# Two edge-sum stages: VectorE's window places read once per step, a run of neighbouring table columns at a time, without the runtime bounds check

## The edit

A helper `read_places` sorts the wanted places of a table row, splits them into runs of neighbours and reads each run with one call for VectorE, with the runtime bounds check left out (the plain `value_load` has it). `Sums.read_bases` is called once at a step's start for all of its groups (and `LateAdjacency.read_bases` with it, in layer 1); `Adjacency.read_bases` is called behind the step's first one-hot, for all its units. The adds take their register from the table that was so read. The tables, the adds, their order and the waits are as before.

```diff
--- before.py
+++ after.py
@@ -600,6 +600,17 @@
         def when(eng, flag):
             return eng.If(eng.value_load(flag[0:1, 0:1], min_val=0, max_val=1) > 0)
 
+        def read_places(row, wanted, most):
+
+            values = {}
+            for _, run in groupby(enumerate(sorted(wanted)), lambda at: at[1] - at[0]):
+                run = [place for _, place in run]
+                _, loaded = nc.values_load_multi_w_load_instructions(
+                    row[0:1, run[0]:run[-1] + 1], engines=[mybir.EngineType.DVE], min_val=0, max_val=most,
+                    skip_runtime_bounds_check_because="order_flag is only set where every window was found to lie inside its table")
+                values.update(zip(run, loaded))
+            return values
+
         def tile_of(t3, t):
 
             return t3[:, ds(t, 1), :].rearrange("p a d -> p (a d)")
@@ -820,15 +831,12 @@
                     rel_tab[:, self.plan.sequence[o], :].unsqueeze(2).to_broadcast([P, GC, w]),
                     ALU.is_equal).then_inc(self.hot_ready, 1)
 
-            def hot_and_add(self, dve, o):
-
-                self.hot(dve, o + 2)
-                if o >= 1:
-                    self.add(dve, o - 1)
+            def read_bases(self, before):
+
+                self.bases = read_places(base_row, [self.plan.sequence[o - 1] for o in before if o >= 1], NPAD)
 
             def add(self, dve, o):
-                g = self.plan.sequence[o]
-                base = dve.value_load(base_row[0:1, g:g + 1], min_val=0, max_val=NPAD)
+                base = self.bases[self.plan.sequence[o]]
                 dve.wait_ge(self.summed, o + 1)
                 if o >= 1:
                     dve.wait_ge(self.added, o)
@@ -846,7 +854,6 @@
 
             def __init__(self, tag, c):
                 self.hot_rows = sb(tag + "adj_hot", [P, HOTS, 2, P + AW], BF16, c)
-                self.bases = {}
                 self.banks = [pb(f"{tag}ps_adj{b}", [P, 512], c) for b in range(2)]
                 self.ps = self.banks[0]
                 self.cleared, self.squared, self.hot_ready, self.counted, self.added, self.passed, self.joined = (
@@ -889,12 +896,15 @@
                                             start=True, stop=True)
                 last.then_inc(self.counted, 1)
 
-            def read_base(self, dve, v, j):
+            def places_of(self, v):
                 g, k = self.tiles_of(v)
-                self.bases[v, j] = dve.value_load(adj_base[0:1, g, k + j:k + j + 1], min_val=0, max_val=DW)
+                return g * GC + k, g * GC + k + 1
+
+            def read_bases(self, units):
+                self.bases = read_places(adj_base[:].rearrange("a g c -> a (g c)"), [place for v in units for place in self.places_of(v)], DW)
 
             def add(self, dve, v):
-                bases = [self.bases.pop((v, j)) for j in range(2)]
+                bases = [self.bases[place] for place in self.places_of(v)]
                 dve.wait_ge(self.counted, v + 1)
                 if v == 0:
                     dve.wait_ge(self.cleared, 1)
@@ -999,12 +1008,11 @@
                 nc.tensor.matmul(self.ps[v % 2][:, 0:MW], self.hot_rows[:, v % HOTS, 0:P], self.hot_rows[:, v % HOTS, P:P + MW],
                                  start=True, stop=True).then_inc(self.counted, 1)
 
-            def read_base(self, dve, v):
-                g, k = self.tile_of_unit(v)
-                self.bases[v] = dve.value_load(adj_base[0:1, g, k:k + 1], min_val=0, max_val=MORE_W)
+            def read_bases(self, units):
+                self.bases = read_places(adj_base[:].rearrange("a g c -> a (g c)"), [DENSE_GROUPS * GC + v for v in units], MORE_W)
 
             def add(self, dve, v):
-                base = self.bases.pop(v)
+                base = self.bases[DENSE_GROUPS * GC + v]
                 dve.wait_ge(self.counted, v + 1)
                 if v == 0:
                     dve.wait_ge(self.cleared, 1)
@@ -1308,23 +1316,25 @@
                     def group(q):
                         if more and parts(groups_of(u), q) and joined_by(u, q):
                             dve.wait_ge(more.joined, joined_by(u, q))
-                        if adjacency:
-                            for v in parts(units_of(u), q):
-                                adjacency.read_base(dve, v, 0)
+                        if q == 0:
+                            sums.read_bases([*groups_of(u), *([sums.groups] if u == plan.sum_steps else [])])
+                            if more:
+                                more.read_bases(late_units_of(u))
                         for o in parts(groups_of(u), q):
-                            sums.hot_and_add(dve, o)
+                            sums.hot(dve, o + 2)
+                            if q == 0 and adjacency:
+                                adjacency.read_bases(units_of(u))
+                            if o >= 1:
+                                sums.add(dve, o - 1)
                         if u == plan.sum_steps and q == 0:
                             sums.add(dve, sums.groups - 1)
                         if adjacency:
-                            for v in parts(units_of(u), q):
-                                adjacency.read_base(dve, v, 1)
                             for v in parts(units_of(u), q):
                                 adjacency.add(dve, v)
                             for i in parts(pieces_of(u), q):
                                 adjacency.join(dve, i, sums.added, groups_added(u, q))
                         else:
                             for v in parts(late_units_of(u), q):
-                                more.read_base(dve, v)
                                 more.low(dve, v + HOTS - 1)
                                 more.add(dve, v)
                             for n in late_join_at(u, q):
```

## The program it belongs to

```python
# x: [3125, 256]; src, dst: [50000], sorted by dst; edges: [50000, 64]
def layer0_gnn(nodes, edges, src, dst, ...):
    messages = concatenate([nodes[src], edges], -1) @ W_message
    agg = segment_sum(messages, dst, 3125)
    h = layer_norm(relu(agg) + nodes)
    return layer_norm(nodes + relu_mlp_skip(h, W, b))

def layer1_gnn(feat, W_self, W_neigh, src, dst):
    h_sparse = maxk(feat @ W_neigh, 32)
    summed = segment_sum(h_sparse[src], dst, 3125)
    deg = segment_sum(ones(50000), dst, 3125)
    return feat @ W_self + summed / maximum(deg, 1)[:, None]

x = x + layer0_gnn(layernorm(x), ...)
x = x + layer0_ffn(layernorm(x), ...)   # 16 experts, best 2
x = x + layer1_gnn(layernorm(x), ...)
x = x + layer1_ffn(layernorm(x), ...)   # 8 experts, best 2
```

## Where the time went without the edit

| | |
|---|---|
| Time, median of 3 runs | 1418.13 us (1416.08 to 1420.53) |
| Profiled execution: its own time, span | 1423.27 us, 1421.5 us |
| PE busy | 1095.9 us (77%) |
| PEld busy | 932.3 us (66%) |
| DVE busy | 736.3 us (52%) |
| ACT busy | 624.6 us (44%) |
| POOL busy | 750.7 us (53%) |
| Granted TensorE clock, mean | 0.877 |
| Layer 0 gathers, POOL line 785 | x260, 253.7 us, 976 ns each |
| Layer 1 gathers, POOL line 785 | x188, 181.4 us, 965 ns each |

### One profiled run, no edit

The page is one execution under the profiler, slowest core; times in us unless marked ns, Lnnn a source line. Parts: engine busy times, 40 slices in busy tenths (PEclk is TensorE's granted clock), DMA queues, the critical chain, the costliest instruction groups (busy, mean ns, idle before and its releaser), DMA issues. The chain is left out here.

```text
span 1421.5 us, 27181 instructions
## 1 busy us (share of the span) xinstructions
PE 1095.9 (77%) x7129; PEld 932.3 (66%) x7130; DVE 736.3 (52%) x2453; ACT 624.6 (44%) x1765; POOL 750.7 (53%) x841
## 2 busy tenths in 40 slices
PE   1389899889997379999993777748889887298870
PEld 1378888879996269999991333337767776297660
DVE  7256777776577711111114899845665244733335
ACT  4667666652233324444443555447652012244330
POOL 6677777776500052222215677357767771167770
PEclk9999999999999589999996899965599895589995
DMA  6655555554400379999992222153333342423238
GB/s 196 170 149 150 139 143 144 149 146 128 125 12 19 114 243 350 354 345 358 342 316 91 76 89 87 43 168 108 109 95 116 115 122 66 158 88 98 95 97 275
DMA packets 186770, 220.02 MB, mean 155 GB/s; under 512 B 69103, under 2 KB 148503, under 8 KB 186382
## 3 DMA queue, kind: packets, MB, share of 16 engines
q1 hardware_dynamic: 148240, 125.81, 27.5%
q0 software_dynamic: 32352, 87.30, 20.8%
q10 hardware_dynamic: 6046, 5.40, 1.3%
HBM read 187.33 MB, written 32.19 MB: 154 GB/s over the span
## 5 line engine op out<-in xcount | busy, mean ns | idle before, releaser
L785 POOL DMA_INDIRECT O0G<-n_rows,src_tab x260 | 253.7, 976 | 97.7 <-issue 87.8
L785 POOL DMA_INDIRECT O1G<-sparse_rows,src_tab x188 | 181.4, 965 | 74.2 <-issue 62.1
L804 PE MATMUL O0ps_sums<-O0OH,O0G 128*128 128x80 f32 x1040 | 134.9, 286 | 14.9 <-DVE sumT L840 13.9
L804 PEld LDWEIGHTS O0ps_sums<-O0OH,O0G 128*128 128x128 f32 x1040 | 129.3, 202 | 22.6 <-issue 11.7
L2028 POOL DMA_INDIRECT e0xs<-token_rows,e0idx x60 | 56.7, 945 | 160.1 <-ACT e0idx L2117 156.0
L2168 DVE TENSOR_TENSOR e0ys<-e0ps_y,NR 128x256 f32<-128x256 f32 x64 | 27.2, 425 | 215.5 <-PE e0ps_y L2087 215.5
L804 PEld LDWEIGHTS O1ps_sums<-O1OH,O1G 128*128 128x128 f32 x752 | 117.1, 242 | 21.0 <-issue 18.4
L804 PE MATMUL O1ps_sums<-O1OH,O1G 128*128 128x80 f32 x752 | 118.1, 325 | 15.8 <-issue 11.6
L2073 PE MATMUL e0ps_h<-e0xT,e0W 128*128 128x128 f32 x1024 | 126.4, 277 | 0.9 <-ACT e0xT L2123 0.9
L2073 PEld LDWEIGHTS e0ps_h<-e0xT,e0W 128*128 128x128 f32 x1024 | 120.9, 194 | 1.5 <-issue 1.5
L2087 PE MATMUL e0ps_y<-e0W,e0hidT 128*128 128x256 f32 x512 | 120.9, 379 | 0.0
(11 more groups left out here) (383 smaller groups left out, 2524.8 us busy)
## 6 DMA issues: line engine op xcount, KB each, us to landing
e0W<-in_L_ffn_w SPq DMA_DIRECT2D x128, 512.0 KB, 5.9
O0EA<-in_edge_attr SPq DMA_DIRECT2D x97, 128.0 KB, 2.7
expert_out<-e0ys SPq DMA_DIRECT2D x64, 128.0 KB, 5.2
O0G<-n_rows,src_tab POOLq DMA_INDIRECT x260
e1W_all<-in_L_ffn_w SPq DMA_DIRECT2D x16, 256.0 KB, 5.5
n_rows<-NR SPq DMA_DIRECT2D x5, 640.0 KB
token_rows<-O0N SPq DMA_DIRECT2D x25, 128.0 KB, 2.7
m0own<-token_rows SPq DMA_DIRECT2D x25, 128.0 KB, 2.2
```

The costliest lines, as they stand in the source:

```text
L785: pool.indirect_dma_start(out=self.G[:, s, k, :], out_offset=None, in_=self.rows_dram, in_offset=bass.IndirectOffsetOnAxis(ap=src_tab[:, g ...
L804: last = nc.tensor.matmul(self.ps[o % 2][0:rows.shape[1], half * P:half * P + WINDOW], rows, self.OH[:, h, k, 0:WINDOW], start=(k == 0), s ...
```

## Timing with the edit

The kernel now needs 1.3% less time.

The changed kernel takes 1399.80 us (median of 4 runs, 1398.95 to 1402.64) against 1418.27 us for the kernel before on the same chips; the ratio is 0.9866, 95% interval 0.9846 to 0.9886. That is 18.5 us or 1.3% faster. Run again beside two of the experiments it gave 0.9853 (0.9831 to 0.9875). The experiments ran on different chips, each with the kernel before beside it, whose median there was 1420.5 to 1423.0 us; so they are compared by their ratios to it.

What follows compares the result with a forecast made beforehand. In layer 0 GpSimd's gathers and TensorE, held back partly by VectorE, were taken as near their limit together. About 10 us from layer 0 and 2 us from layer 1 gave 1418 - 12 = 1406 us, range 1390 to 1419 us.

Steps and rivals of the forecast that it cites:

- the gain of layer 0: Layer 0: removing register reads and checks before VectorE's adds gains half of TensorE's 20.6 us of waits, about 10 us.
- the gathers' pace allows little more than the lag: Layer 0: TensorE's 19.5 us lag behind the last gather leaves room for about 10 us; gathers forbid much more.
- The 2 us for layer 1: Layer 1: VectorE idles 13.2 us before one-hots, TensorE waits 12.6 us for adds; only 2 us taken as gained.
- The rival named: Reads gathered at a step's start delay the one-hot; 1 us net in each of 22 steps gives about 1440 us; slower 0.10.
- the net: At step starts, the longer reads' cost is more likely small against the twelve or so single reads replaced; faster 0.70.

## Looking back

### Why the prediction was right, and where its size was off

**The direction and the place were right.** 1406 us was forecast, 12 us less than before, with a range of 1390 to 1419 us; 1399.8 us was measured, 18.5 us less. The reason given was that in layer 0 TensorE ran behind the gathers because it waited for VectorE's adds, and that VectorE was held up by its register reads, since every add needs its column in a register. Two facts bear this out. Leaving out one gather in four of the old kernel's layer 0 changed nothing (1425.3 us, 1.0006 of before), so the gathers did not pace it. And the change confined to layer 0 gave all of the gain (0.986), confined to layer 1 none (0.9994). A better clock is not the cause: from the first gather of layer 0 to the last product on gathered rows TensorE's granted clock was 0.96 before and 0.96 after.

**The main cause is the bounds check.** A read with its check took 303 + 190 + 23 = 516 ns of VectorE's sequencer (509 ns where the check took 183 ns). The old kernel with only the check left out, all 349 reads still single and in their old places, took 1396.9 us, 0.982 of before (0.9785 to 0.9855); that is 1.8%, at least the whole of what the change gave (0.9866). The reason is seen where a read stands between a one-hot and the add behind it. In the old kernel, from VectorE's timeline (start, duration, idle time before in brackets):

```profile
256.55 0.49 DVE L818 TENSOR_TENSOR O0OH<-iota_w,rel_tab 128x320 f32<-128x320 f32 x1
257.38 0.41 DVE L840 TENSOR_TENSOR sumT<-sumT,O0ps_sums 128x240 f32 x1 [0.33 <-issue]
```

and with the check alone left out:

```profile
253.86 0.48 DVE L824 TENSOR_TENSOR O0OH<-iota_w,rel_tab 128x320 f32<-128x320 f32 x1
254.27 0.41 DVE L846 TENSOR_TENSOR sumT<-sumT,O0ps_sums 128x240 f32 x1
```

The sequencer reads while the engine still works. In the old kernel the load starts with the one-hot, at 256.6 us, and the last instruction of its check starts at 257.1 us, when the one-hot is over; without checks the sequencer is ahead, and the load starts at 253.7 us, before the one-hot does. So a read costs only what sticks out behind the instruction before it. Where that is short, a read without a check sticks out too: behind an add of 0.18 us the same kernel idles 0.35 us.

```profile
251.49 0.18 DVE L846 TENSOR_TENSOR sumT<-sumT,O0ps_sums 65x32 f32 x1
252.02 0.85 DVE L911 TENSOR_TENSOR adj<-adj,O0ps_adj 128x200 f32 x2 [0.35 <-issue]
```

Such pieces are few: from 100 to 330 us VectorE's idle time before its adds that no other engine ended is 6.9 us there, and 34.5 us in the old kernel. Two more versions agree. Taking away all 108 us of unchecked loads gave 1392.3 us (0.9804, an interval of 0.9766 to 0.9842 that holds the 0.982), and packing them into 89 aligned loads of 31 us gave 0.9825, no difference.

**The term that was mis-sized is the gain of layer 0.** Half of TensorE's 20.6 us of waits for VectorE's adds between 100 and 330 us was taken as gained, about 10 us; the half was a choice, with no row behind it. In the changed kernel that wait is 3.3 us, so 17.3 us went, and TensorE took on 11.6 us of waits for gathers instead, since it had caught up. Layer 0's last product on gathered rows came 19.4 us earlier, close to the 18.5 us of the whole. TensorE's idle time from the first gather to that product explains 11.3 us of this (48.7 us before, 37.4 us after). The other 8.1 us is busy time of the same 2617 matmuls, 310.2 us before and 302.1 us after, for which the prediction had no term. The runs do not show its cause, and part of it may be chance: the kernel changed in layer 1 alone, whose layer 0 is the old one, took 304.7 us, at a granted clock of 0.98.

**That the gathers' pace allows little more than the lag held by luck.** The prediction counted on the 19.5 us by which TensorE was behind the last gather, and took the gathers' 1.30 us from one to the next as their own pace. But in the old kernel GpSimd waited 9.9 us for TensorE to free a slot (in the row below and 0.6 us on its other products), so that pace was partly VectorE's too. After the change it waits 1.6 us, the last gather starts 8.8 us earlier, and the lag falls by 10.6 us, to 8.9 us; the two together are the 19.4 us. Leaving out one gather in four now brings a further 1.5%, where it brought nothing before.

```profile
POOL O0G L785 <- PE O0ps_sums L804: 9.3, 6, 3.4
```

**The 2 us for layer 1 were not there.** They were taken because VectorE idled before the count one-hots and TensorE waited for its adds there too. From its first gather to its last product on gathered rows layer 1 took 252.9 us before and 253.4 us after. The idle time before the count one-hots (13.2 us in 130 us) went, but a read of six or seven columns, up to 1.6 us long, and one or two short ones now stand before the first one-hot of a step, and VectorE idled 15.8 us there. With single unchecked reads left in place the same stretch took 248.1 and 246.1 us in two profiles, against 253.4 and 251.8 us in two of the changed kernel, so the gain existed and the new place of the reads gave it back.

**The rival named was real, and the net was judged rightly.** It was that reads gathered at a step's start hold up the one-hot. With one read for each place there, the kernel took 1423.2 us (1.0034), all of the gain lost, and with the check kept 1473.1 us (1.0369). In the changed kernel, reading by runs shortens the block enough that only some 4 us are lost: 1402.1 us beside 1397.5 us for unchecked reads in place, in one comparison on one chip, with intervals (0.9831 to 0.9875, 0.98 to 0.9838) that just touch. What was wrong is the view of which part helps: the prediction counted reads, checks and places as one saving, and the runs are not the saving.

What stays open: whether reads by runs at a step's start lose those 4 us in layer 1 alone. The profiles of that one comparison say so, since layer 0 from its first gather to its last such product takes 336.4 us in the changed kernel and 335.9 us with unchecked reads in place, and layer 1's stretch 251.8 us and 246.1 us; but no run mixed the two forms. The cause of the shorter busy time of layer 0's matmuls is open too.

### What to carry to other kernels

Look at a sequencer's own rows for the load and its check when an engine idles on issue before instructions with a computed address. Here a read that the sequencer made behind an instruction longer than itself was free (303 ns behind a one-hot of 480 ns), a read of 516 ns there was not, and neither was one of 303 ns behind an add of 180 ns. So make the single read fit before collecting reads into a block, which takes away what hides them. If reads are to be collected, collect whole blocks of four columns that start at a multiple of four: such a load took 337 to 361 ns in 86 of 89 cases, little more than that of one column (303 ns). When an engine looks like the limit, take a quarter of its work away: here this showed that the gathers did not pace the kernel before and partly pace it after, which no busy share told. Look at the granted clock beside it, since that may move too (0.96 to 1.00 here).

### What the runs showed of the hardware

The time of a load of neighbouring columns into registers depends on where it starts. In the changed kernel's trace a load of one column took 306 to 320 ns, of two 520 to 547 ns, of three 739 to 760 ns, of four that start off a multiple of four 964 ns or more: about 215 ns for each further column. But four columns that start at a multiple of four took 349 to 354 ns and eight 596 to 616 ns. Six took 0.83 us from a multiple of four and 1.40 to 1.42 us from elsewhere, seven 1.05 to 1.07 us and 1.62 to 1.63 us. From a multiple of four this fits whole fours at the low price and the rest one by one; from elsewhere it fits every column singly, also where a whole aligned four lies inside the run, as it does in each of those runs of seven. So three neighbours read at once took 739 ns or more against 909 ns for three single loads of 303 ns, a small saving, and in the version with aligned fours the median load was 343 ns for one table and 342 ns for the other.
